# TensorE signals five groups of passes by a drain that raises the semaphore instead of by the last matmul

## What was changed

In the named groups the last matmul (or transpose) no longer carries the increment. A drain instruction of TensorE follows the group and carries it: it is done when the engine has finished the work ahead of it. Pass 1, the segment sums, the relational attention pass and the second typed pass keep the increment on the last matmul. The number of drains that this adds is 104 for each kind of group and pass: 416 in graph passes 2 and 3, 104 in the relational scores, 416 in the first typed pass and 208 in the message pass, 1144 in all.

```diff
@@ -1932,7 +1932,7 @@
             M.matmul(ps[:, 1, 0:NBLK], ones[0:EP, :], cnt[0:EP], start=True, stop=True).then_inc(cnt_ps, 1)
             join.to("slots")
 
-            def sums(q, w, out_of, ready="relu", rhs=None, taken=None):
+            def sums(q, w, out_of, ready="relu", rhs=None, taken=None, emptied=False):
 
                 def body(t):
                     pe.wait_ge(q["onehot"], t.n + 1)
@@ -1945,7 +1945,10 @@
                     for j in range(B):
                         x = rhs(t, j) if rhs else msg[:, t.s4, j, 0:w]
                         ins = M.matmul(out_of(t, j), oh[:, t.s4, j, :], x, start=True, stop=True)
-                    ins.then_inc(q["sums"], 1)
+                    if emptied:
+                        pe.drain().then_inc(q["sums"], 1)
+                    else:
+                        ins.then_inc(q["sums"], 1)
                 return body
 
             def edge_terms(t):
@@ -1956,7 +1959,10 @@
                 for j in range(B):
                     ins = M.matmul(ps[:, 2 * t.h if t.of else 0, j * P:(j + 1) * P], ear[0:EA + 1, t.h, j * P:(j + 1) * P],
                                    wt[0:EA + 1, o:o + D], start=True, stop=True)
-                ins.then_inc(qg["edge"], 1)
+                if t.of:
+                    pe.drain().then_inc(qg["edge"], 1)
+                else:
+                    ins.then_inc(qg["edge"], 1)
 
             def keys_spread(t):
 
@@ -1988,7 +1994,7 @@
                 pe.wait_ge(qg["acc"], t.n * B - 3 * B)
                 for j in range(B):
                     ins = M.matmul(ps[:, 4 + t.s4, j * P:(j + 1) * P], msg[:, t.s4, j, 0:D], oh[:, t.s4, j, :], start=True, stop=True)
-                ins.then_inc(qg["sums"], 1)
+                pe.drain().then_inc(qg["sums"], 1)
 
             def gine_products(l):
 
@@ -2085,7 +2091,7 @@
                         M.matmul(ps[:, 5 + t.h, j * NCODE:(j + 1) * NCODE], by_src, KP[:, i, :], start=(i == 0), stop=(i == 2))
                     ins = M.matmul(ps[:, 4 + 3 * t.h, j * 3 * NREL:(j + 1) * 3 * NREL], by_dst,
                                    QP[:, bass.ds(blocks[j], 1), :, :].rearrange("p a i r -> p (a i r)"), start=True, stop=True)
-                ins.then_inc(ql["node"], 1)
+                pe.drain().then_inc(ql["node"], 1)
             def value_products(t):
                 b = t.k
                 if not isinstance(b, int) or b >= NBLK:
@@ -2173,14 +2179,16 @@
                 pe.wait_ge(qm["scores"], t.n + 1)
                 if t.late(2):
                     pe.wait_ge(qm["scanned"], t.n - 1)
-                M.transpose(ps[0:B * NHEAD, 4 + t.h, 0:P], small3[:, t.s4, 0:B * NHEAD], ident[:, :]).then_inc(qm["rows"], 1)
+                M.transpose(ps[0:B * NHEAD, 4 + t.h, 0:P], small3[:, t.s4, 0:B * NHEAD], ident[:, :])
+                pe.drain().then_inc(qm["rows"], 1)
 
             def turn_maxima(t):
                 pe.wait_ge(qm["scanned"], t.n + 1)
                 if t.late(1):
                     pe.wait_ge(qm["picked"], t.n)
                 pe.sem_inc(pe_go, 1)
-                M.transpose(ps[:, 0, 0:B * NHEAD], sf[:, t.h, :], ident[0:B * NHEAD, 0:B * NHEAD]).then_inc(qm["back"], 1)
+                M.transpose(ps[:, 0, 0:B * NHEAD], sf[:, t.h, :], ident[0:B * NHEAD, 0:B * NHEAD])
+                pe.drain().then_inc(qm["back"], 1)
 
             def max_lookups(t):
                 pe.wait_ge(qm["onehotT"], t.n + 1)
@@ -2191,7 +2199,7 @@
                     for i in range(3):
                         ins = M.matmul(ps[:, 2 + t.h, j * P:(j + 1) * P], oT[:, t.h, 0, j * P:(j + 1) * P],
                                        QB[i][:, bass.ds(blocks[j], 1), :].rearrange("p a d -> p (a d)"), start=(i == 0), stop=(i == 2))
-                ins.then_inc(qm["node"], 1)
+                pe.drain().then_inc(qm["node"], 1)
 
             def max_sums(t):
                 pe.wait_ge(qm["onehot"], t.n + 1)
@@ -2200,7 +2208,7 @@
                     pe.wait_ge(qm["ch_acc"], t.n * 2 - 2)
                 for j in range(B):
                     ins = M.matmul(ps[:, 6 + t.h, 9 * j:9 * j + 9], oh[:, t.s4, j, :], gm[:, t.s4, j, 0:9], start=True, stop=True)
-                ins.then_inc(qm["sums"], 1)
+                pe.drain().then_inc(qm["sums"], 1)
 
             def node_rows(q, rhs, out_of, count, free):
 
@@ -2365,10 +2373,10 @@
                     M.matmul(o, ear[:, t.h, j * P:(j + 1) * P], MW[:, 0:D], start=True, stop=False)
                     for i in range(3):
                         ins = M.matmul(o, oN[:, t.h, j * P:(j + 1) * P], rows_at(NP[i], D)(blocks[j]), start=False, stop=(i == 2))
-                ins.then_inc(qp["node"], 1)
+                pe.drain().then_inc(qp["node"], 1)
 
             pe.wait_ge(dve_made, node_parts)
-            run(pe, [(4, sums(qp, D + 1, pair(D + 1))), (2, nd_mp)])
+            run(pe, [(4, sums(qp, D + 1, pair(D + 1), emptied=True)), (2, nd_mp)])
             pe.wait_ge(qp["acc"], NB * B)
             pe.wait_ge(w_in, in_w["kron"])
             M.transpose(ps[0:NBLK, 7, 0:P], agg3[:, :, D], ident[:, :]).then_inc(pn_full, 1)
```

## The program it belongs to

```python
def layer0(x):                                   # three graph passes
    for l in range(3):
        m = relu(x[src] + edge_attr_64 @ We[l] + be[l])
        agg = segment_sum(m, dst)
        x = layer_norm(relu(relu((x + agg) @ W1[l] + b1[l]) @ W2[l] + b2[l]), gamma[l], beta[l])
    return x

def layer1(h):                                   # relational attention, 5 relations
    for r in range(5):
        e = leaky_relu((h @ WQ[r])[dst] @ a_q + (h @ WK[r])[src] @ a_k)
        attn = softmax of e over the edges of type r that end in one node
        out = out + segment_sum(where(type == r, (h @ WV[r])[src] * attn, 0), dst)
    return elu(out)

def layer2(x):                                   # typed attention, 8 heads, 3 node and 5 edge types
    scores = (Q[dst] * (K[src] @ W_edge[type])).sum(-1) / 4 * mu[:, type].T
    w = softmax of scores over the edges that end in one node
    h = layer_norm(x + segment_sum(V[src] * w, dst) @ W_out + b_out)
    return layer_norm(h + gelu(h @ W1 + b1) @ W2 + b2)

def layer3(x):                                   # message pass
    m = relu(concat(x[src], x[dst], edge_attr_32) @ W1.T + b1) @ W2.T + b2
    return layer_norm(x + relu(segment_sum(m, dst) @ Wu.T + bu))
```

## Baseline

| what | value |
|---|---|
| time, median of 3 | 4833.59 us |
| profiled execution, its span | 6112.1 us |
| instructions | 84333 |
| TensorE matmul busy | 3161.1 us (52%) |
| VectorE busy | 2694.9 us (44%) |
| GpSimd busy | 2778.5 us (45%) |
| ScalarE busy | 720.4 us (12%) |
| mean granted TensorE clock | 0.708 of full speed |

### Profiler output for the unedited kernel

One profiled execution on the slowest core, in us unless ns is written; L12 is line 12 of the kernel. 1 busy time (PEld: TensorE's weight loads), 2 busy tenths in 40 slices (PEclk: granted clock), 3 DMA queues, 4 the chain that ended last, 5 costly groups with the idle time before them and its releaser, 6 DMA issues.

```text
span 6112.1 us, 84333 instructions
## 1 busy us (share of the span) xinstructions
PE 3161.1 (52%) x20404; PEld 2807.1 (46%) x20405; DVE 2694.9 (44%) x8095; ACT 720.4 (12%) x1742; POOL 2778.5 (45%) x2911
## 2 busy tenths in 40 slices
PE   0000688886444544445200541567555588756666
PEld 0000688885444444444100520454444488655555
DVE  5100466665333433336200692463555566644443
ACT  0000111112001110011000100351000000310101
POOL 3677444444666456661576005102555500055652
PEclk9999866666666666666655555897555589877776
DMA  5332333343222222223433502536555534122222
GB/s 193 86 77 72 100 104 104 104 107 77 64 63 64 51 70 64 63 64 68 139 107 95 108 1 69 121 90 178 145 146 145 138 106 126 37 70 73 73 73 47
DMA packets 625001, 562.67 MB, mean 92 GB/s; under 512 B 234267, under 2 KB 520568, under 8 KB 624760
## 3 DMA queue, kind: packets, MB, share of 16 engines
q0 software_dynamic: 99328, 211.51, 14.6%
q1 hardware_dynamic: 385592, 227.67, 13.2%
q10 hardware_dynamic: 139968, 122.20, 7.5%
HBM read 417.01 MB, written 144.06 MB: 92 GB/s over the span
## 4 chain that ended last, share of the span: by engine, by line
another core or an unknown queue 27%; PE 25%; issue 21%; DVE 12%; DVEq 5%; POOL 5%; DMA 3%; ACT 1%; SPq 1%; ACTq 0%; POOLq 0%
POOL arena L851 4%; PE ps L1957 4%; DVE HA L867 3%; PE ps L2283 3%; PE ps L2128 2%; PE ps L1979 2%; PE ps L2150 2%; PE ps L1990 2%; DVEq L290 2%; PE ps L1977 2%; DVE oh L867 2%; DVEq L867 1%; DVE mraw L867 1%; DVE arena L867 1%
## 5 line engine op out<-in xcount | busy, mean ns | idle before, releaser
L821 POOL DMA_INDIRECT ring<-table_gine,idx x1248 | 1180.5, 946 | 993.8 <-DVE mraw L867 507.7
L867 DVE TENSOR_TENSOR mraw<-ps,ring 128x512 f32<-128x512 f32 x416 | 286.5, 689 | 1052.8 <-remote 746.2
L821 POOL DMA_INDIRECT ring<-table_msg,idx x416 | 396.4, 953 | 759.6 <-DMA table_msg<-arena 501.1
L1990 PE MATMUL ps<-oh,msg 128*128 128x128 f32 x1664 | 353.6, 381 | 655.7 <-DVE HA L867 358.4
L851 POOL DMA_INDIRECT arena<-table_keys_values,idx x416 | 396.7, 954 | 629.9 <-DVEq L188 362.7
L1990 PEld LDWEIGHTS ps<-oh,msg 128*128 128x128 f32 x1664 | 318.8, 285 | 679.2 <-DVE HA L867 573.6
L1957 PE MATMUL ps<-wt,ear 65*128 65x128 f32 x2496 | 497.8, 365 | 127.4 <-DVE mraw L867 94.1
L867 DVE TENSOR_TENSOR HA<-HA,ps 128x128 f32 (+1 forms) x1664 | 475.4, 286 | 161.6 <-DVE HA L867 79.5
L1957 PEld LDWEIGHTS ps<-wt,ear 65*128 65x128 f32 x2496 | 457.4, 274 | 149.0 <-DVE mraw L867 105.6
L807 POOL DMA_INDIRECT slot_records<-arena,slotr x400 | 390.6, 976 | 218.6 <-issue 137.3
L1653 ACT ACTIVATE msg<-mraw 128x512 f32<-128x512 f32 x416 | 261.9, 630 | 1838.0 <-DVE mraw L867 989.1
(11 more groups left out here) (383 smaller groups left out, 6577.8 us busy)
## 6 DMA issues: line engine op xcount, KB each, us to landing
ear<-edge_attr_T SPq DMA_DIRECT2D x312, 128.0 KB
ear<-slot_rows ACTq DMA_DIRECT2D x312, 128.0 KB
oh<-slot_rows ACTq DMA_DIRECT2D x104, 256.0 KB
slot_values<-arena SPq DMA_DIRECT2D x104, 256.0 KB
ring<-slot_values SPq DMA_DIRECT2D x104, 256.0 KB, 3.1
slot_records<-msg SPq DMA_DIRECT2D x32, 650.0 KB, 11.5
arena<-slot_records SPq DMA_DIRECT2D x104, 200.0 KB
edge_attr_T<-arena ACTq DMA_DIRECT2D x104, 192.0 KB
```

Of the source, the lines that this page charges most:

```text
L821: pool.indirect_dma_start(out=ring[:, k % 4, j, 0:width], out_offset=None, in_=table[:, :], in_offset=bass.IndirectOffsetOnAxis(ap=idx[:, ...
L867: return V.tensor_tensor(o, x, y, op)
L1990: ins = M.matmul(ps[:, 4 + t.s4, j * P:(j + 1) * P], msg[:, t.s4, j, 0:D], oh[:, t.s4, j, :], start=True, stop=True)
```

## Forecast, written ahead of the run

GpSimd's gathers, 5.0 us a batch, were taken to bound the kernel where the change acts; of about 300 us of drain time some 20 us should show, making 4850 us likeliest, range 4760 to 4960 us.

## On the chip

Change in run time: +2.6%.

The changed kernel takes 4962.57 us (median of 4 runs, 4958.52 to 4991.59) against 4838.47 us for the kernel before in the same set of runs. The ratio is 1.0262, 95% interval 1.0221 to 1.0302: slower by 124 us.

What follows compares the result with a forecast made beforehand.

Steps and rivals of the forecast that it cites:

- GpSimd sets the pace where the change acts: Where drains are added: a gather every 1.25 us, 5.0 us a batch, leaves TensorE 0.8 us or more to spare.
- the sum: Message pass: two drains were to bring TensorE from 4.2 us to about 4.9 us a batch, close to GpSimd's 5.0 us.
- A drain costs 0.2 us, and 0.4 us where a register load follows: All 1144 drains: 0.2 us for one alone, 0.4 us ahead of a register load, about 300 us of TensorE time.
- Four drains bring TensorE from 3.8 to 4.8 us a batch, under 5.0 us: First typed pass: TensorE's batch rises from 3.8 to about 4.8 us, so GpSimd's 5.0 us should hide most of it.
- A tenth to a twentieth of the drains' time shows: First typed and message passes: of about 300 us of drain time, some 20 us should show in the kernel's time.
- The increment on the matmul is not seen late: Group hand-over: VectorE starts 0.13 us after the last matmul's modelled end, so little could be gained.
- the way to a faster kernel: All 1144 groups: the drain releases its reader 0.1 us sooner, giving about 4750 us; chance 0.25 for faster by over 1%.

## Review

### Why the prediction was wrong

The main cause: in the first typed pass four drains in each batch, with a load of block registers behind one of them, lift the time that TensorE needs for one batch, its round, over the 5.0 us that GpSimd needs for the batch's four gathers. The pass takes 630.0 us instead of 525.0 us, 6.06 instead of 5.05 us a batch. With drains in that pass alone the kernel took 4927.81 us against 4826.81 us before, 101 us of a total loss of 124 us.

- "GpSimd sets the pace where the change acts": right in graph passes 2 and 3 and nearly so in the message pass. With 416 drains in the two graph passes they took 1076.9 to 1080.9 us, without them 1078.7 us. The message pass took 519.7 to 527.5 us with drains and 517.4 to 520.2 us without. It had more room than the sum gave it (4.2 us of matmuls a batch, and 4.9 us with two drains, where 4.2 + 0.2 + 0.4 is 4.8): with its drains in, TensorE's matmuls take 281.75 / 79.5 = 3.5 us a batch at a granted clock of 0.89; the 4.2 us were read at 0.77, in the profiled execution that took 6112.1 us.
- "A drain costs 0.2 us, and 0.4 us where a register load follows": right for two of the four, 0.2 to 0.3 us of gap ahead of each transpose. The one where the load follows was mis-sized by nearly three: the gap behind the maxima sums is 1.15 us on average, 0.71 us of it the load in the batch shown. Loading the registers while the sums still ran, ahead of the same drain, cut the pass from 628.0 to 560.2 us. The fourth, behind the transposed maxima, leaves 0.45 us on average and not 0.2 us. The 0.4 us had been taken from a group of another pass in which the loads may well have run under matmuls.
- "Four drains bring TensorE from 3.8 to 4.8 us a batch, under 5.0 us": this is the step that failed and turned 100 us into 20. The room was read rightly: without drains in this pass TensorE's matmuls take 304.66 / 80 = 3.8 us of a batch, and the 1.2 us that are left it spends almost wholly waiting for data. What was too small is the term for the drains. In the kernel after, the gaps come to (500 - 334.04) / 80 = 2.1 us a batch where 1.0 us had been put, and the matmul rows themselves grew from 3.8 to 334.04 / 80 = 4.2 us, where nothing had been put. That makes 6.25 us a batch in the stretch from 3300 to 3800 us, and 6.06 us over the whole pass.
- "A tenth to a twentieth of the drains' time shows": a share spread evenly is not how it goes. With the drain behind the maxima sums alone the kernel lost nothing that can be measured (1.0016 with an interval that holds 1), with the three others alone nothing either (1.0002), with all four 101 us. The traces say why: the one alone adds 1.0 us of gap and 0.1 us of matmul time (312.29 / 80 = 3.9 us), the three together leave TensorE 316.59 us busy of 400 us, 4.0 us a batch, and 1.0 us of gaps. Each fits into 5.0 us, and 3.8 us with both additions is about 6 us. Up to the limit a stop is free, beyond it every tenth of a microsecond is paid 104 times.
- The relational scores weren't counted. A batch there takes 2.4 us, in turn between TensorE and VectorE, not at the pace of gathers; 104 drains cost 25 us in that stage (276.2 against 250.7 us), 0.25 us each.
- "The increment on the matmul is not seen late": right, and so the way to a faster kernel, a drain that releases its reader sooner, doesn't exist. ScalarE starts 0.13 us after the modelled end of the transposed maxima with the drain (3507.01 to 3507.14) and 0.11 us after it without (3508.57 to 3508.68); from the start of that transpose it is 0.41 and 0.42 us. With the drains kept but the increment back on the matmuls the kernel took 4944.26 us, ratio 1.0232: what costs is the stop.

The Trainium skill, "PSUM — Partial Sum Buffer", section "Engine vs sequencer instructions", wants the increment on the matmul itself and leaves a drain for a stand-alone barrier, which waits until the engine is fully idle. The trace agrees: behind the drain the sequencer's register load starts only at 3503.35 us, when the sums have ended (3502.92 us). The Trainium skill, "TensorE: Matmul & The Clock Gate", section "Step-by-step: what each phase is for", says that TensorE pulls weight loads ahead of matmuls in flight. Without a drain the traces show it: the first weights of a transpose loaded at 3507.80 us while the last lookup ran until 3508.11 us; with the drain the same weights were loaded at 3506.09 us, 0.2 us after the last lookup had ended.

Open: why the register load takes twice as long where it stands behind a drain; the message pass's cost is within what single profiled executions differ by, and the relational scores' 25 us are read from the traces; no kernel with drains there alone was run.

### What to carry to other kernels

A drain behind a group stops TensorE's sequencer as well: whatever it would have done ahead of time, register loads above all, comes after the matmuls instead of under them, so put such loads ahead of a drain or keep the increment on the last matmul, which reaches its reader just as soon. Ask of each stage how long TensorE waits for data in a round (1.2 us of 5.0 us here), and count for each stop the whole gap that it opens and what it adds to the matmuls behind it (2.4 us together here), not the 0.2 us that one short stop shows: added stops are free up to the room and paid in full beyond it, so testing each stop alone can show nothing where all together cost 2%. And where a profiled execution takes a quarter longer than the timed ones, don't read room from its pace.

### What was not expected of the hardware

- A register load on TensorE's sequencer takes long: 0.33 us is its median over the kernel after (728 loads, one for the four block numbers of a batch), and 0.69 us in the first typed pass, where it stands behind a drain (3300 to 3800 us, 0.33 to 0.75 us). With the drain ahead of it as the only one it is 0.48 us, and with all four drains but the load ahead of the first 0.33 us (medians, 3300 to 3700 us).
- A drain is cheap as a signal: a reader starts within about 0.02 us of where the matmul's own increment would have let it start, measured from the modelled end of the last matmul.
- In graph pass 2 TensorE's matmul rows add up to 333.50 us of 400 with drains and 300.19 us without (1250 to 1650 us, in the kernel with drains in the first typed pass alone), at granted clocks of 0.50 and 0.51, for 81 and 80 batches at the same pace of 5.0 us.
